# A relational graph network: window patterns by eight VectorE operations, one per tile, in place of one over all eight tiles

## The chip, the cores and the metric

One core of one Trainium2 chip runs the whole program. The metric is device time in microseconds, the median of several executions. One further execution was taken with the hardware profiler, and every time below that stands in a row is from it.

## The reference, cut to what matters

6250 nodes with 64 features, 200000 edges sorted by destination, 8 edge types. Two graph layers are computed; the second, the relation layer, is the one that the change touches.

```python
def _L1_gnn_ref(features, weight_r, src, dst, etype):
    deg = jax.ops.segment_sum(jnp.ones(dst.shape, dtype=features.dtype), dst, num_segments=N)
    hw = jnp.einsum('nd,rdf->rnf', features, weight_r)
    msg = hw[etype, src] / deg[dst][:, None]
    M = jax.ops.segment_sum(msg, dst, num_segments=N)
    updated = jax.nn.relu(0.2 * features + 0.8 * M)
    return jnp.where((deg > 0)[:, None], updated, features)

h = jnp.maximum(_layernorm(x), 0.0)
x = x + _L0_gnn_ref(h, src, dst, W1_1, W2_1, W1_2, W2_2)
h = jnp.maximum(_layernorm(x), 0.0)
x = x + _L1_gnn_ref(h, weight_r, src, dst, edge_type_8)
```

## The kernel before, in words

The program runs in stages, each a block in which every engine has its own instruction list and waits on semaphores. `prepare` and `build` sort the edges into tiles and build an adjacency matrix, `aggregate` and `convolve` (each run twice) are the first layer, `relation_table` multiplies the node features by the eight weights and writes the table `relation_rows` to memory, and `relate` sums over the edges. `relate` is about half of the time, and the change is in it.

`relate` sums the nodes in two ways at once. For the dense part it builds a count matrix for pairs of nodes: VectorE makes one-hot patterns of four pairs at a time (`batch`: one operation of line 1343, four "key" operations of line 1347), TensorE multiplies them (`build_pair`, L1440), ScalarE copies the result out of PSUM (L1254), TensorE multiplies it by the features (`use_slice`, L1453), VectorE takes the sums of a unit (`take_unit`, L1380), and TensorE weighs the units (L1480) once an iteration.

For the rest of the nodes the table's rows are fetched edge by edge. GpSimd issues one indirect DMA for each tile of 128 edges (`gathered_rows`, L1319): 8 tiles make a window (`GATHERS = 8`), 4 windows stand in the buffer at a time (`SLOTS = 4`), and 28 iterations of 4 windows make 112 windows and 896 gathers. The gather reads its 128 row numbers from the SBUF column `m.row_index[:, at:at + 1]`. TensorE opens a window with a matmul of zeros (L1463) and then adds a tile a step (`sum_tile`, L1468): gathered rows times a one-hot pattern that says to which of 128 nodes an edge belongs. That pattern, `window_hot`, is what the change touches. VectorE makes it for a whole window in `window_hots` (L1366) by comparing a row 0..127 with the eight values of each partition. At the window's end VectorE adds the bank to the sums (`add_window`, L1374).

The order of each engine's work is written out by hand. An iteration has 48 steps, and each step of TensorE is `build_pair`, `use_slice` and, in the first 8 of every 12 steps, `sum_tile`. VectorE makes a batch of patterns for every 4 steps, two batches ahead of their use, and after batch 2, 5, 8 and 11 calls `window_hots` for the next window. `window_hot` has two buffers. TensorE waits for two things at a window's first tile:

```python
t.wait_ge(hot_ready, SLOTS * i + (k + 1))
t.wait_ge(rows_in[k], 16 * GATHERS * i + 16 * GATHERS)
```

GpSimd waits only for the buffer of the window four back (`used`).

Of the kernel before, what the change touches and what calls it, by code (L numbers as in the profile page):

```python
# [26 lines left out]
P = 128  # L27
# [6 lines left out]
ALU = mybir.AluOpType  # L34
# [12 lines left out]
WIN = 128  # L47
# [75 lines left out]
def bcast(ap, axis, shape):  # L123
    return ap.unsqueeze(axis).broadcast_to(shape)
# [1046 lines left out]
GATHERS = 8  # L1171
SLOTS = 4
# [25 lines left out]
def relate(nc, z, m, d, sem):  # L1198
# [7 lines left out]
    hot_ready, used, added = (sem(f"relate_{n}") for n in ("hot", "used", "added"))  # L1206
# [15 lines left out]
    with ExitStack() as ctx:  # L1222
# [4 lines left out]
        hot = ctx.enter_context(nc.sbuf_tensor("window_hot", [P, 2, GATHERS, WIN], F32R))  # L1227
# [28 lines left out]
        with nc.Block() as block:  # L1256
# [67 lines left out]
            def _(v):  # L1324
# [10 lines left out]
                with v.Else():  # L1335
# [27 lines left out]

                    def window_hots(i, k):
                        v.wait_ge(used, SLOTS * i + (k + 1))
                        v.tensor_tensor(hot[:, k % 2, :, :], bcast(m.iota_row[:, 0:WIN], 1, [P, GATHERS, WIN]),  # L1366
                                        bcast(m.in_window[:, bass.ds(GATHERS * SLOTS * i + GATHERS * k, GATHERS)], 2,
                                              [P, GATHERS, WIN]), ALU.is_equal).then_inc(hot_ready, 1)

                    def add_window(i, k):  # L1370
                        v.wait_ge(used, SLOTS * i + (k + 3))
# [17 lines left out]
                    v.memset(sums[z.D:P, DCOL:DCOL + z.NP - z.DENSE], 0.0).then_inc(added, 1)  # L1389
                    v.sem_inc(weighted, 1)  # L1390
                    window_hots(0, 0)
                    with v.Fori(0, z.ITERS) as i:
                        for j in range(STEPS // BATCH):
                            copy_before(i, FIRST // BATCH + j)
                            batch(i, FIRST // BATCH + j)
                            if j % 2 == 0:
                                take_unit(i, j // 2)
                            if j % 3 == 2:
                                window_hots(i, j // 3 + 1)
                            if j in (3, 6, 9, 11):  # L1400
                                add_window(i, (j - 1) // 3)
# [231 lines left out]
```

## Time and profile before

| what | value |
|---|---|
| median of 3 runs | 2409.73 us (2408.09 to 2410.88) |
| the profiled execution | 2405.35 us, of which its span 2403.2 us |
| first gather issued, last one issued | 1151.0 us, 2349.6 us |
| first window opened, last one opened | 1171.5 us, 2351.4 us |

The span is what the engines' records cover; 2.2 us of the execution lie outside it. In the rows below PE is TensorE, DVE VectorE, ACT ScalarE, POOL GpSimd. The POOL record of a gather is the time that GpSimd takes to issue it, not the transfer. "<-issue" behind an idle time says that the trace shows no instruction whose end released the engine; a wait for a DMA of this kind appears so.

### The profile page before, as it was taken

What the parts mean: (1) busy time and instruction counts of PE and PEld (TensorE: products, weight loads), DVE (VectorE), ACT (ScalarE), POOL (GpSimd) and SP (SyncE); (2) the same over time, 40 slices, a digit from 0 to 9 for tenths busy, and PEclk for the clock granted to TensorE, in tenths of its full rate; (3) what the DMA queues carried; (4) which work ended last, traced back from release to release, by engine and by line L of the source; (5) the groups of instructions that cost most, each with busy time, mean ns of one, the idle gap of its engine ahead of it and who ended that gap; (6) DMA issues with size and microseconds to landing.
All of it is one profiled execution on the core that took longest, in us unless ns stands there. A gap on an engine that the chain in (4) does not pass through costs nothing.

```text
span 2403.2 us, 60612 instructions
## 1 busy us (share of the span) xinstructions
PE 2156.3 (90%) x22294; PEld 1719.0 (72%) x22294; DVE 1456.4 (61%) x3028; ACT 1506.3 (63%) x2395; POOL 1035.5 (43%) x958
## 2 busy tenths in 40 slices
PE   2788888879997999889799999999999999999997
PEld 1555555569996999833577777777777777777776
DVE  8899999931115000464766576666666667666663
ACT  0799797830003000023889898888888889898884
POOL 2122511000000000000677777777777777777770
PEclk9999999989996999755899999999999999999997
DMA  4345444479982999336211111111111111111111
GB/s 108 143 196 210 196 196 193 191 305 358 362 326 89 363 367 360 131 122 260 85 49 49 49 49 49 49 49 49 47 47 51 47 50 50 50 50 48 50 49 35
DMA packets 75050, 332.30 MB, mean 138 GB/s; under 512 B 26506, under 2 KB 28042, under 8 KB 62314
## 3 DMA queue, kind: packets, MB, share of 16 engines
q1 hardware_dynamic: 41694, 267.34, 28.9%
q0 software_dynamic: 30240, 61.99, 9.9%
q10 hardware_dynamic: 3036, 1.93, 0.4%
q8 instruction: 47, 0.77, 0.1%
q14 instruction: 33, 0.27, 0.0%
HBM read 223.61 MB, written 107.57 MB: 138 GB/s over the span
## 4 chain that ended last, share of the span: by engine, by line
PE 49%; issue 2%; DVE 0%; ACT 0%; DVEq 0%; ACTq 0%
PE pair_bank L1440 20%; PE general_turn_relation L1453 10%; PE unit_bank L1453 10%; PE window L1468 5%; PE general_acc_relation L1480 3%; PE window L1511 0%; PE unit_bank L1511 0%; PE window L1463 0%; DVE general_sums_relation L1387 0%; DVE general_hot_relation L1347 0%; DVE tile_base L1347 0%; DVE src_index L1343 0%; ACT pair_fields L1254 0%; DVE s L1415 0%; ACT general_place_relation L1298 0%
## 5 line engine op out<-in xcount | busy, mean ns | idle before, releaser
L1319 POOL DMA_INDIRECT gathered_rows<-relation_rows,row_index x896 | 926.9, 1034 | 1018.5 <-issue 1018.5
L1440 PE MATMUL pair_bank<-general_hot_relation,src_index 128*128 128x392 bf16 x1824 | 464.0, 337 | 10.9 <-DVE general_hot_relation L1347 9.9
L866 PE MATMUL sums<-parts,a_in 128*128 128x193 bf16 x4802 | 424.1, 250 | 35.1 <-DMA a_in<-adjacency 33.1
L866 PEld LDWEIGHTS sums<-parts,a_in 128*128 128x128 bf16 x4802 | 416.9, 142 | 42.5 <-DMA a_in<-adjacency 19.9
L1254 ACT CAST pair_fields<-pair_bank 128x784 f16<-128x784 f32 x456 | 347.1, 820 | 123.8 <-PE pair_bank L1440 119.9
L1254 ACT CAST s<-pair_bank 128x784 f16<-128x784 f32 x456 | 364.7, 812 | 34.7 <-PE pair_bank L1440 32.4
L596 ACT CAST a_buf<-pair 128x784 bf16<-128x784 f32 x392 | 317.9, 833 | 54.7 <-PE pair L555 43.6
L1254 ACT CAST unit_a<-pair_bank 128x784 f16<-128x784 f32 x456 | 347.2, 818 | 4.5 <-PE pair_bank L1440 0.7
L1347 DVE TENSOR_SCALAR general_hot_relation<-iota_pair,pair_keys 128x784 bf16<-128x784 f16 x912 | 325.9, 419 | 0.0
L1468 PE MATMUL window<-window_hot,gathered_rows 128*128 128x128 f32 x896 | 273.8, 306 | 45.6 <-issue 45.6
L501 DVE TENSOR_TENSOR low_hot_buf<-iota,fields_twice 128x2048 bf16<-128x2048 bf16 x196 | 239.0, 1219 | 18.6 <-PE pair L555 10.5
L540 PE MATMUL degree<-a_buf,ident 128*128 128x392 bf16 x784 | 199.0, 336 | 55.1 <-ACT a_buf L596 44.6
L1374 DVE TENSOR_TENSOR general_sums_relation<-window,general_sums_relation 128x156 f32 x112 | 35.9, 320 | 321.2 <-PE window L1468 313.5
L407 POOL DMA_INDIRECT pair_fields<-edge_fields,pair_row x49 | 102.3, 2088 | 296.0 <-PE general_turn_deg L534 131.8
L1440 PE MATMUL pair_bank<-tile_base,src_index 128*128 128x392 bf16 x912 | 228.6, 332 | 1.3 <-DVE tile_base L1347 0.7
L555 PEld LDWEIGHTS pair<-key_hot_buf,low_hot_buf 128*128 128x128 bf16 x3136 | 176.2, 99 | 68.8 <-DVE key_hot_buf L501 27.1
L555 PE MATMUL pair<-key_hot_buf,low_hot_buf 128*128 128x98 bf16 x3136 | 208.5, 209 | 7.7 <-DVE key_hot_buf L501 6.8
L1468 PEld LDWEIGHTS window<-window_hot,gathered_rows 128*128 128x128 f32 x896 | 170.3, 190 | 55.1 <-issue 54.6
L501 DVE TENSOR_TENSOR key_hot_buf<-iota,fields_twice 128x1568 bf16<-128x1568 bf16 x196 | 189.5, 967 | 0.0
L1039 ACT COPY uvt<-uv_turn 128x512 f32<-128x512 f32 (+1 forms) x28 | 14.9, 533 | 273.5 <-PE uv_turn L1020 272.8
L1343 DVE TENSOR_TENSOR src_index<-iota,pair_low 128x512 bf16<-128x512 bf16 x342 | 144.3, 422 | 63.1 <-PE pair_bank L1440 48.9
L1347 DVE TENSOR_SCALAR tile_base<-iota_pair,pair_keys 128x784 bf16<-128x784 f16 x456 | 161.5, 415 | 0.0
(207 smaller groups left out, 2765.3 us busy)
## 6 DMA issues: line engine op xcount, KB each, us to landing
a_in<-adjacency SPq DMA_DIRECT2D x98, 1568.0 KB, 8.4
adjacency<-a_buf SPq DMA_DIRECT2D x98, 784.0 KB, 3.3
relation_rows<-tab SPq DMA_DIRECT2D x7, 2048.0 KB, 6.5
gathered_rows<-relation_rows,row_index POOLq DMA_INDIRECT x896
relation_rows<-tab SPq DMA_DIRECT2D x7, 1536.0 KB, 5.3
edge_fields<-edge_field SPq DMA_DIRECT2D x1, 1568.0 KB, 7.0
out<-s SPq DMA_DIRECT2D x1, 1536.0 KB
pair_fields<-edge_fields,pair_row POOLq DMA_INDIRECT x49, 3.4
```

What stands on the lines that cost most here:

```text
L501: ins = v.tensor_tensor(hot[:, n % 2, :, :].rearrange("p j (w t) -> p j w t", t=2), bcast(m.iota16[:, 0:cols].rearrange("p (w t) -> p w t" ...
L540: mm = t.matmul(degree[:, 0:z.KEYS], m.ident16[:, :], a_buf[:, g % per_block, c * z.KEYS:(c + 1) * z.KEYS], start=(g == 0 and c == 0), sto ...
L555: mm = t.matmul(bank[g % 2][:, p // 4, col:col + z.PCOLS], low[:, k, j, :], keys[:, k, j, :], start=True, stop=True)
L596: a.copy(a_buf[:, q, :].rearrange("p (c k) -> p c k", c=2), bank[g % 2][:, :, 0:z.KEYS]).then_inc(copied, 1)
L866: mm = t.matmul(bank[u][:, 0:cols], a_in[:, u, k::z.NB], m.parts[:, k, :], start=(k == 0), stop=(k == z.NB - 1))
L1254: return copy(out, pair_bank[n % 2][:, :, 0:z.KEYS].rearrange("p c (k r) -> p c k r", r=z.R))
L1319: g.indirect_dma_start(rows[:, k, j, :], None, table, bass.IndirectOffsetOnAxis(ap=m.row_index[:, at:at + 1], axis=0)).then_inc(rows_in[k] ...
L1343: v.tensor_tensor(low[:, n % DEPTH, :, :].rearrange("p j (w t) -> p j w t", t=2), bcast(m.iota16[:, :].rearrange("p (w t) -> p w t", t=2), ...
L1347: ins = v.tensor_scalar(keys[n % DEPTH][:, j, :], m.iota_pair[:, :], m.pair_key[:, bass.ds(at + j, 1)], None, ALU.is_equal)
L1440: mm = t.matmul(pair_bank[n % 2][:, c, 0:z.KEYS], low[:, n // BATCH % DEPTH, n % BATCH, :], keys[n // BATCH % DEPTH][:, n % BATCH, c * z.K ...
L1453: mm = t.matmul(unit_bank[u % 2][:, 0:P], m.halves[:, k, :, :].rearrange("p k f -> p (k f)"), a_buf[u % 3][:, k, :], start=(k == 0), stop= ...
L1468: mm = t.matmul(window_bank[:, z.STEP * j:z.STEP * j + WIN], rows[:, k, j, :].bitcast(F32R), hot[:, k % 2, j, :], start=False, stop=(j == ...
```

## The change

Only `window_hots` changes. One comparison over 8 x 128 elements, whose second operand is a broadcast tensor, becomes eight comparisons over 128 elements each, whose second operand is one value per partition; the last of them signals `hot_ready`. The waits, the buffers and the place in VectorE's list stay.

```diff
 def window_hots(i, k):
     v.wait_ge(used, SLOTS * i + (k + 1))
-    v.tensor_tensor(hot[:, k % 2, :, :], bcast(m.iota_row[:, 0:WIN], 1, [P, GATHERS, WIN]),
-                    bcast(m.in_window[:, bass.ds(GATHERS * SLOTS * i + GATHERS * k, GATHERS)], 2,
-                          [P, GATHERS, WIN]), ALU.is_equal).then_inc(hot_ready, 1)
+    first = GATHERS * SLOTS * i + GATHERS * k
+    for g in range(GATHERS):
+        ins = v.tensor_scalar(hot[:, k % 2, g, :], m.iota_row[:, 0:WIN],
+                              m.in_window[:, bass.ds(first + g, 1)], None, ALU.is_equal)
+    ins.then_inc(hot_ready, 1)
```

VectorE's list where `window_hots` is called ahead of the loop, the difference of the two programs; the MEMSETs clear the sums:

```order
 L1343 TENSOR_TENSOR src_index<-iota,pair_low 128x512
 L1347 TENSOR_SCALAR tile_base<-iota_pair,pair_keys 128x784 x4
-L1388 MEMSET general_sums_relation 64x16
-L1389 MEMSET general_sums_relation 64x2752
-L1366 TENSOR_TENSOR window_hot<-iota_row,in_window 128x1024
-L1392 UNCONDITIONAL_BRANCH
-L1392 ISA
+L1390 MEMSET general_sums_relation 64x16
+L1391 MEMSET general_sums_relation 64x2752
+L1368 TENSOR_SCALAR window_hot<-iota_row,in_window 128x128 x8
+L1394 UNCONDITIONAL_BRANCH
+L1394 ISA
```

Nothing but the pattern's one operation has become eight; the lines behind it move by two numbers. Inside the loop, at the first of the four calls, VectorE's list reads so before (ISA and REGISTER_ALU are the sequencer's own, here the address that depends on the loop's count):

```order
L1380 TENSOR_SCALAR parts<-unit_bank,unscale 128x128
L1365 ISA
L1366 ISA
L1366 TENSOR_TENSOR window_hot<-iota_row,in_window 128x1024
L1341 REGISTER_ALU
L1343 ISA
L1343 TENSOR_TENSOR src_index<-iota,pair_low 128x512
L1347 ISA
L1347 TENSOR_SCALAR general_hot_relation<-iota_pair,pair_keys 128x784
```

and in the changed kernel, where the pair of L1368 rows stands eight times and the last of them is shown with what follows:

```order
L1368 ISA
L1368 TENSOR_SCALAR window_hot<-iota_row,in_window 128x128
L1341 REGISTER_ALU
L1343 ISA
L1343 TENSOR_TENSOR src_index<-iota,pair_low 128x512
L1347 ISA
L1347 TENSOR_SCALAR general_hot_relation<-iota_pair,pair_keys 128x784
```

What followed one operation and its address now follows eight pairs of them. The key operations of L1347 have the same form, an ISA row and a TENSOR_SCALAR, in both kernels. No instruction of another engine moves.

## Rows read from the trace of the kernel before

**Rows 1.** The page: engine totals; then groups by line (busy us, mean ns | idle before).

```profile
PE 2156.3 (90%) x22294; PEld 1719.0 (72%) x22294; DVE 1456.4 (61%) x3028; ACT 1506.3 (63%) x2395; POOL 1035.5 (43%) x958
...
L1319 POOL DMA_INDIRECT gathered_rows<-relation_rows,row_index x896 | 926.9, 1034 | 1018.5 <-issue 1018.5
...
L1347 DVE TENSOR_SCALAR general_hot_relation<-iota_pair,pair_keys 128x784 bf16<-128x784 f16 x912 | 325.9, 419 | 0.0
L1468 PE MATMUL window<-window_hot,gathered_rows 128*128 128x128 f32 x896 | 273.8, 306 | 45.6 <-issue 45.6
...
L1343 DVE TENSOR_TENSOR src_index<-iota,pair_low 128x512 bf16<-128x512 bf16 x342 | 144.3, 422 | 63.1 <-PE pair_bank L1440 48.9
```

**Rows 2.** Most of the loop: busy us and records of each engine, clock, DMA share, GB/s.

```profile
1361.00:2361.00 1000.00, 961.14 (x10354) 768.75 (x10352) 657.47 (x1722) 869.19 (x1147) 763.52 (x743) 1.00 0.19 49
```

**Rows 3.** Order of time, TensorE: the opening matmul of windows 0, 4, 28 and 32.

```profile
1171.55 0.23 PE L1463 MATMUL window<-zeros 128*128 128x156 bf16 x1
...
1212.04 0.23 PE L1463 MATMUL window<-zeros 128*128 128x156 bf16 x1
...
1467.18 0.23 PE L1463 MATMUL window<-zeros 128*128 128x156 bf16 x1
...
1509.28 0.23 PE L1463 MATMUL window<-zeros 128*128 128x156 bf16 x1
```

**Rows 4.** Order of time, TensorE: start, length, work, idle before.

```profile
1518.68 0.23 PE L1463 MATMUL window<-zeros 128*128 128x156 bf16 x1
1520.86 0.30 PE L1468 MATMUL window<-window_hot,gathered_rows 128*128 128x128 f32 x1 [1.95 <-issue]
```

**Rows 5.** The gathers' own row: shortest, median and longest ns.

```profile
L1319 POOL DMA_INDIRECT gathered_rows<-relation_rows,row_index x896: 940/947/4905, 1151.0 to 2349.6; - x180
```

**Rows 6.** Order of time, GpSimd: the gathers' issues.

```profile
1506.61 0.94 POOL L1319 DMA_INDIRECT gathered_rows<-relation_rows,row_index  x1 [0.30 <-issue]
...
1510.78 1.37 POOL L1319 DMA_INDIRECT gathered_rows<-relation_rows,row_index  x1 [0.30 <-issue]
1512.45 2.76 POOL L1319 DMA_INDIRECT gathered_rows<-relation_rows,row_index  x1 [0.30 <-issue]
...
1518.18 1.03 POOL L1319 DMA_INDIRECT gathered_rows<-relation_rows,row_index  x1 [0.30 <-issue]
1519.52 1.03 POOL L1319 DMA_INDIRECT gathered_rows<-relation_rows,row_index  x1 [0.31 <-issue]
```

**Rows 7.** Order of time, VectorE, in the same stretch.

```profile
1507.01 1.42 DVE L1347 TENSOR_SCALAR general_hot_relation<-iota_pair,pair_keys 128x784 bf16<-128x784 f16 x4
...
1510.61 1.41 DVE L1347 TENSOR_SCALAR tile_base<-iota_pair,pair_keys 128x784 bf16<-128x784 f16 x4
...
1512.20 1.21 DVE L1366 TENSOR_TENSOR window_hot<-iota_row,in_window 128x1024 fp32r<-128x1024 f32 x1
1513.34 0.41 DVE L1343 TENSOR_TENSOR src_index<-iota,pair_low 128x512 bf16<-128x512 bf16 x1
1513.67 1.42 DVE L1347 TENSOR_SCALAR general_hot_relation<-iota_pair,pair_keys 128x784 bf16<-128x784 f16 x4
...
1519.65 1.21 DVE L1366 TENSOR_TENSOR window_hot<-iota_row,in_window 128x1024 fp32r<-128x1024 f32 x1
```

**Rows 8.** Order of time, GpSimd: first and last of the long gathers.

```profile
1192.11 1.55 POOL L1319 DMA_INDIRECT gathered_rows<-relation_rows,row_index  x1 [0.30 <-issue]
...
2333.60 1.49 POOL L1319 DMA_INDIRECT gathered_rows<-relation_rows,row_index  x1 [0.30 <-issue]
```

**Rows 9.** VectorE's float32 operations at the program's start, in order of time.

```profile
5.04 0.28 DVE L170 TENSOR_SCALAR ident<-iota_row,iota_part 128x128 f32<-128x128 f32 x1
5.25 1.60 DVE L171 TENSOR_SCALAR ident<-iota_row,iota_part 128x128 bf16<-128x128 f32 x1
```

**Rows 10.** VectorE's groups by line and shape.

```profile
L1366 DVE TENSOR_TENSOR window_hot<-iota_row,in_window 128x1024 fp32r<-128x1024 f32 x113 | 137.4, 1216 | 0.0
...
L134 DVE TENSOR_SCALAR h<-h 128x3136 f32<-128x3136 f32 x1 | 1.8, 1794 | 0.0
```

## The prediction

> **What bounds the kernel now.** I read the page first. TensorE is busy for 90% of the span, so everything seems to hang on it; the one suspicious sign is the 45.6 us that it idles before L1468, the tile matmuls, released by "issue" [rows 1]. In the 1000 us of the loop TensorE is busy for 961 us, ScalarE for 869, GpSimd for 764 and VectorE for 657, at a full granted clock [rows 2]. None of these shares says who sets the pace; the order of time does.
>
> Window 0 opens at 1171.55 and window 4, one iteration later, at 1212.04: 40.49 us for an iteration in which the gathered rows were there [rows 3]. Windows 28 and 32 open 42.10 us apart [rows 3], and over all 112 windows, from 1171.5 to 2351.4, the mean is 10.63 us a window or 42.5 an iteration. So TensorE loses about 2 us an iteration, some 56 us over the 28. Where: window 33 opens at 1518.68 and its first tile starts at 1520.86, after 1.95 us idle [rows 4]. The eighth gather of that window left GpSimd at 1518.18 + 1.03 = 1519.21 [rows 6], 1.65 us before that matmul. Wherever TensorE stalls at a window's first tile, the distance is this 1.6 to 1.8 us, while VectorE's pattern for window 33 had been ready at 1513.4 [rows 7]. GpSimd itself is never held back: each of the gathers shown starts 0.30 us after the one before it ended [rows 6]. From 1151.0 to 2350.6 it issues 896 gathers [rows 5], 1199.6 us of which 926.9 are busy [rows 1], and the rest is just those 0.30 us, 896 times. That is 1.339 us a gather, 10.71 a window, slower than TensorE's 10.1. The bound of the stage is GpSimd's issuing.
>
> A gather takes 0.940 us at best, 0.947 in the median and 1.034 in the mean [rows 1, 5]. The mean's excess is 0.094 x 896 = 84 us. One slow gather at the start (4.905 [rows 5]) is 4 us of it; 80 us fall in the loop. What makes them is seen beside VectorE. The gather at 1512.45 takes 2.76 us [rows 6]: the pattern operation runs from 1512.20 to 1513.41, over the gather's start [rows 7]. The gather at 1519.52 takes 1.03 [rows 6]: here the pattern operation starts 0.13 us after it [rows 7]. So a gather that starts while the pattern operation runs is held until that ends and then takes another 0.8 us; one that has started is not. I went through all gathers with this rule: 41 were so held, from the one at 1192.11 (1.55 us) to that at 2333.60 (1.49) [rows 8], with 32 us of excess together, 0.79 each. The other 48 us belong to the 342 chains of four key operations (one L1343 operation heads each [rows 1]), 0.14 us a chain, mostly as 1.03 in place of 0.94, at worst as 1.37 [rows 6] under the chain of 1510.61 [rows 7].
>
> **The change, part by part.** It removes 113 operations of 1.216 us [rows 10]. With them go the 41 holds: 32 us off GpSimd's issuing, because the second tensor operand is gone.
>
> It adds 904 operations of 128 float32 elements with a scalar per partition. The nearest row is the same operation on the same row of numbers at the program's start, 0.28 us long, the next starting 0.21 us after it [rows 9]. The long form, 3136 elements, takes 1.794 us [rows 10], 0.57 ns an element, where the pattern operation (1.216 us for 1024, 1.19 ns) takes twice that. Eight at 0.21 make a chain of 1.75 us to its last end. The other bound is the pitch of the key operations, which have the sequencer's row between them as these have: (1.42 - 0.42) / 3 = 0.334 us [rows 1, 7], so 8 x 0.334 = 2.7 us. I take 1.75, since the key operations carry 784 elements.
>
> For VectorE that is 0.5 us more a window (at most 1.5). It is hidden: VectorE is busy for 66% of the loop [rows 2], 7.0 of 10.6 us a window, and 8.5 at the upper bound leaves 2 us. The pattern made at 1512.20 is first needed after 1518.68 [rows 4, 7], 6.5 us later. Queued behind it are the next batch's L1343 and L1347 operations, for whom TensorE waits; they are made eight steps ahead, and eight steps of TensorE last over 6 us (12 steps a window of 10). If that cover were gone, each microsecond would cost 112 us.
>
> What the new chain does to gathers is the term that matters. Key chains are scalar operations on a fast float16 form, and the trace has no chain of short float32 ones beside gathers. By length, 0.14 x 1.75 / 1.42 = 0.17 us a window, 19 us in all. By the length of a single operation, since a gather may be let go at the end of an operation and not of the chain, 0.14 x 0.21 / 0.334 = 0.09, 10 us. I take 0.14, as a chain of keys: 16 us. Bounds: nothing at all (0 us), if the short operations do not touch GpSimd; and 0.14 x 2.7 / 1.42 = 0.27 a window, 30 us.
>
> The Trainium skill speaks against this change. Its page "SBUF — State Buffer", section "Who interferes with whom", says that a scalar operation in a two-port mode locks GpSimd out of the port pair that descriptor generation writes through, and that a tensor_tensor with two SBUF inputs takes only the read side, which descriptor generation is inferred not to need. By that the removed operation would cost nothing and the new chain be pure loss, +10 to +30 us. The trace disagrees on the first half: the gather at 1512.45 was held by just such an operation [rows 6, 7], as an indirect gather also reads its row numbers from SBUF.
>
> Sum: -32 + 16 = -16 us on GpSimd's issuing. It passes on in full, for GpSimd stays the bound: 1199.6 - 16 = 1183.6 us for 112 windows is 42.3 an iteration, above TensorE's 40.49. The profiled execution took 2405.35, its span 2403.2; the changed one would take 2389.3. The median of the runs shown is 4.4 us above the profiled execution, so I predict 2393 us. Own range of this case: -32 + 0 and -32 + 30, or 2378 to 2408.
>
> **The rivals.**
> *The chain holds a gather to its end (slower).* Eight operations back to back may leave GpSimd no gap. For: the gather at 1512.45 ended at 1515.21, 0.12 us after the end of the key chain (1515.09), after it had already been freed at 1513.41 [rows 6, 7]. Against: the gather at 1506.61 took 0.94 with keys running from 1507.01 on [rows 6, 7], and 0.14 us a chain could not be, if chains of 1.42 us held each gather to the end. Price: a gather comes every 1.34 us, the first to fall into a chain of 1.75 waits for 1.75 - 0.67 = 1.08 us on average, 112 x 1.08 = 121, less 32: +89, 2499 us. It decides from 32 / 112 = 0.29 us a window; at 0.14 it is half way there.
> *Equal exchange.* The new chain costs about 0.29 us a window, because short operations come more often and each catches a gather. For: twice as many operation ends as in a key chain. -32 + 32: 2410 us.
> *No touch at all.* The output is of another float32 kind than L134's, and if that keeps the short operation at the slower 1.19 ns an element it may, with a single tensor operand, leave GpSimd alone: -32 us, 2378 us. It would be seen as operations longer by 128 x 0.6 ns = 0.08 us, 0.36 in all, and a chain of 8 x 0.29 = 2.3 us, hidden as above.
>
> **How the numbers follow.** My forecast 0.57; no touch 0.09; equal exchange 0.14; the chain holds gathers 0.20, where half of it lies at a part of the price, from 2415 up. The range from 2377 to 2415 holds the first three and leaves out the last. A measurement of this kernel tells about 0.2%, 5 us, from no change. Faster: the first case but for its upper edge, and the second, 0.63. Same: equal exchange and that edge, 0.16. Slower: 0.21.
>
> **What the changed profile would show.** L1368 with 904 operations of about 0.28 us, starting 0.21 apart. The gathers' mean down from 1034 to about 1016 ns, with none of the 1.5 and 1.8 us kind beside `window_hot`, and GpSimd's last gather some 16 us earlier. TensorE's idle time before L1468 down from 45.6 to about 30 us, and no new idle time before L1440. I am wrong if gathers that start in the new chain take 2 us, or if L1368's pitch is above 0.4 us and TensorE begins to wait for patterns.

## The result, and the profile after

The changed kernel takes 2379.86 us (median of 4 runs, 2375.97 to 2382.56) beside 2408.91 us of the kernel before in the same runs: a ratio of 0.9881, 95% interval 0.9858 to 0.9903. The forecast was 2393 us, or 0.993. The direction and the range held; the gain is 29 us where 17 were forecast. The same kernel run twice more, on other occasions, gave 0.9856 (0.9824 to 0.9888) and 0.9872 (0.9853 to 0.9891). The profiled execution of the changed kernel has a span of 2380.4 us.

The page of the changed kernel: engine totals, then groups by line (busy us, mean ns | idle before).

```profile
PE 2154.4 (91%) x22294; PEld 1719.0 (72%) x22294; DVE 1505.0 (63%) x3819; ACT 1506.5 (63%) x2395; POOL 1007.9 (42%) x958
...
L1319 POOL DMA_INDIRECT gathered_rows<-relation_rows,row_index x896 | 899.2, 1004 | 1022.7 <-issue 1022.7
...
L1470 PE MATMUL window<-window_hot,gathered_rows 128*128 128x128 f32 x896 | 273.8, 306 | 22.6 <-issue 22.6
...
L1368 DVE TENSOR_SCALAR window_hot<-iota_row,in_window 128x128 fp32r<-128x128 f32 x904 | 189.7, 296 | 0.1
```

VectorE does 49 us more and the kernel is faster, because GpSimd's gathers are quicker: 1004 ns in the mean in place of 1034, 30 ns x 896 = 27 us, and TensorE waits 22.6 us at the tile matmuls in place of 45.6 [rows 1].

The same 1000 us of the loop as in [rows 2], and the gathers' own row as in [rows 5]:

```profile
1361.00:2361.00 1000.00, 976.17 (x10509) 785.89 (x10507) 705.02 (x2397) 877.07 (x1163) 740.62 (x742) 0.99 0.19 49
```

```profile
L1319 POOL DMA_INDIRECT gathered_rows<-relation_rows,row_index x896: 940/952/4607, 1155.5 to 2326.4; - x180
```

GpSimd issues from 1155.5 to 2327.4, 1171.9 us in place of 1199.6: 27.7 less. The span shrank by 22.8 only, since in this execution the stages ahead, which the change does not touch, ended 4.5 us later.

VectorE in order of time in the changed kernel, at one of the windows, and GpSimd beside it:

```profile
1425.55 1.65 DVE L1368 TENSOR_SCALAR window_hot<-iota_row,in_window 128x128 fp32r<-128x128 f32 x8
1427.11 0.42 DVE L1343 TENSOR_TENSOR src_index<-iota,pair_low 128x512 bf16<-128x512 bf16 x1
1427.44 1.42 DVE L1347 TENSOR_SCALAR general_hot_relation<-iota_pair,pair_keys 128x784 bf16<-128x784 f16 x4
```

```profile
1424.49 1.03 POOL L1319 DMA_INDIRECT gathered_rows<-relation_rows,row_index  x1 [0.30 <-issue]
1425.83 1.01 POOL L1319 DMA_INDIRECT gathered_rows<-relation_rows,row_index  x1 [0.30 <-issue]
1427.14 1.85 POOL L1319 DMA_INDIRECT gathered_rows<-relation_rows,row_index  x1 [0.30 <-issue]
```

The eight last 1.65 us to their last end, a start each 0.195 us. The gather at 1425.83 starts inside the chain, in the second of the eight, and takes 1.01 us. It ends at 1426.84, and 0.82 us before that, at 1426.02, the second operation ended (1425.55 + 0.195 + 0.28): it was held to the end of one operation and not of the chain. Gathers that started 0.2 to 0.3 us into the old operation took 1.8 to 2.8 us. The next one, at 1427.14, starts in the last of the eight, as L1343 has just begun at 1427.11, and takes 1.85.

I sorted each kernel's gathers by what VectorE was running when they started, and added up what they took beyond 0.94 us (their excess). The records of two operations in a row overlap by about 0.08 us; "pattern, then L1343" are the gathers that started while both ran. These sums of the records carry the study:

| excess of the gathers, us | all | pattern | pattern, then L1343 | keys L1347 | L1343 |
|---|---|---|---|---|---|
| before | 84.6 | 32.9 | 6.5 | 36.0 | 3.5 |
| changed | 56.9 | 6.6 | 8.8 | 32.1 | 4.2 |
| changed, second time | 58.0 | 6.3 | 9.3 | 32.4 | 4.7 |
| changed, third time | 51.3 | 7.6 | 2.8 | 30.9 | 4.0 |
| no pattern in the loop | 43.6 | 0 | 0 | 31.5 | 5.1 |

The three profiles of the changed kernel show that one execution differs from the next by up to 7 us in this sum, so each row is known no better than that. The third column is a place of its own: 34 gathers of the kernel before started there, and 27 of them were held until 0.82 us after the end of L1343. One of them, VectorE and GpSimd, behind the pattern operation of 1258.01, which ends at 1259.22:

```profile
1259.14 0.41 DVE L1343 TENSOR_TENSOR src_index<-iota,pair_low 128x512 bf16<-128x512 bf16 x1
```

```profile
1259.19 1.18 POOL L1319 DMA_INDIRECT gathered_rows<-relation_rows,row_index  x1 [0.30 <-issue]
```

### The profile page after: what moved, and what is told of

It is laid out like the page before. It is cut to its first block, busy times and chain, and to the rows that moved or that the text cites. A ratio compares the mean times of both kernels' runs of the same rounds, so it can differ in the third digit from the quotient of the medians.

```text
span 2380.4 us, 62187 instructions
## 1 busy us (share of the span) xinstructions
PE 2154.4 (91%) x22294; PEld 1719.0 (72%) x22294; DVE 1505.0 (63%) x3819; ACT 1506.5 (63%) x2395; POOL 1007.9 (42%) x958
## 4 chain that ended last, share of the span: by engine, by line
PE 50%; issue 1%; DVE 0%; ACT 0%; DVEq 0%; ACTq 0%
PE pair_bank L1442 21%; PE general_turn_relation L1455 10%; PE unit_bank L1455 10%; PE window L1470 5%; PE general_acc_relation L1482 3%; PE window L1513 0%; PE unit_bank L1513 0%; PE window L1465 0%; DVE general_sums_relation L1389 0%; DVE general_hot_relation L1347 0%; DVE tile_base L1347 0%; DVE src_index L1343 0%; ACT pair_fields L1254 0%; DVE s L1417 0%; ACT general_place_relation L1298 0%
## 5 line engine op out<-in xcount | busy, mean ns | idle before, releaser
L1319 POOL DMA_INDIRECT gathered_rows<-relation_rows,row_index x896 | 899.2, 1004 | 1022.7 <-issue 1022.7
L1442 PE MATMUL pair_bank<-general_hot_relation,src_index 128*128 128x392 bf16 x1824 | 463.8, 336 | 10.7 <-DVE general_hot_relation L1347 9.9
L1347 DVE TENSOR_SCALAR general_hot_relation<-iota_pair,pair_keys 128x784 bf16<-128x784 f16 x912 | 329.9, 423 | 0.0
L1470 PE MATMUL window<-window_hot,gathered_rows 128*128 128x128 f32 x896 | 273.8, 306 | 22.6 <-issue 22.6
L1442 PE MATMUL pair_bank<-tile_base,src_index 128*128 128x392 bf16 x912 | 229.9, 334 | 0.6 <-DVE tile_base L1347 0.4
L1368 DVE TENSOR_SCALAR window_hot<-iota_row,in_window 128x128 fp32r<-128x128 f32 x904 | 189.7, 296 | 0.1
L1343 DVE TENSOR_TENSOR src_index<-iota,pair_low 128x512 bf16<-128x512 bf16 x342 | 144.2, 422 | 41.7 <-PE pair_bank L1442 26.9
```

The lines of the kernel that those rows point to most:

```text
L1319: g.indirect_dma_start(rows[:, k, j, :], None, table, bass.IndirectOffsetOnAxis(ap=m.row_index[:, at:at + 1], axis=0)).then_inc(rows_in[k] ...
L1347: ins = v.tensor_scalar(keys[n % DEPTH][:, j, :], m.iota_pair[:, :], m.pair_key[:, bass.ds(at + j, 1)], None, ALU.is_equal)
L1368: ins = v.tensor_scalar(hot[:, k % 2, g, :], m.iota_row[:, 0:WIN], m.in_window[:, bass.ds(first + g, 1)], None, ALU.is_equal)
L1442: mm = t.matmul(pair_bank[n % 2][:, c, 0:z.KEYS], low[:, n // BATCH % DEPTH, n % BATCH, :], keys[n // BATCH % DEPTH][:, n % BATCH, c * z.K ...
L1470: mm = t.matmul(window_bank[:, z.STEP * j:z.STEP * j + WIN], rows[:, k, j, :].bitcast(F32R), hot[:, k % 2, j, :], start=False, stop=(j == ...
```

## The experiments

Two theories. A, the prediction's: the bound is GpSimd's issuing, and the removed operation held gathers because it has two tensor operands in SBUF. B: what counts is how long one operation lasts, and any form cut in eight would do. Against both stands C: VectorE's time or something else moved TensorE.

**No pattern in the loop (few).** The in-loop chain is cut to one element, and both buffers are filled once ahead of the loop (not shown in the cut), so the kernel leaves out the right patterns.

```diff
-for g in range(GATHERS):
-    ins = v.tensor_scalar(hot[:, k % 2, g, :], m.iota_row[:, 0:WIN], m.in_window[:, bass.ds(first + g, 1)], ...)
+ins = v.tensor_scalar(hot[:, k % 2, 0, 0:1], m.iota_row[:, 0:1], m.in_window[:, bass.ds(first, 1)], ...)
```

> Leaves out the window patterns inside the loop: both buffers are filled once ahead of it, and each call makes a single element, so the sums are those of wrong patterns. It gives the floor of what any cheaper pattern can reach. If holds by the pattern operation were the cost and GpSimd's issuing the bound: the 33 us of holds and the 7 us inside the chain are gone, and with no pattern ahead of L1343 the 9 us of holds there too; 84.6 - 33 = 52 us of excess or a little less, last gather 33 to 40 us earlier than before, so about 2370 us. If VectorE's time were the cost, the gain would be the pattern's 1.2 us of VectorE a window and nothing would show in the gathers.

Measured 0.985 of before (0.982 to 0.9881), 2371.3 us, with 43.6 us of excess. TensorE's matmul row in it:

```profile
L1477 PE MATMUL window<-window_hot,gathered_rows 128*128 128x128 f32 x896 | 273.9, 306 | 10.2 <-issue 10.1
```

So the pattern operation of before cost GpSimd 84.6 - 43.6 = 41 us, and the chain of eight costs 8 to 14 (51.3, 56.9 and 58.0 less 43.6). The 41 are from one profile of each; the run times say 1.5% or 36 us, between 29 and 43. VectorE is busy for only 586 us of the same 1000 in this loop, yet against the changed kernel little is left to win: TensorE waits for 10 us at the tile matmuls. This alone does not rule C out, since VectorE's time went with the pattern; the next run and ts_twice do.

**Eight operations with the old operand (tt8).** This separates A from B.

```diff
-ins = v.tensor_scalar(hot[:, k % 2, g, :], m.iota_row[:, 0:WIN],
-                      m.in_window[:, bass.ds(first + g, 1)], None, ALU.is_equal)
+ins = v.tensor_tensor(hot[:, k % 2, g, :], m.iota_row[:, 0:WIN],
+                      m.in_window[:, bass.ds(first + g, 1)].broadcast_to([P, WIN]), ALU.is_equal)
```

> Eight operations a window as in the change, but with the tensor operand of before (two SBUF tensors). If the length of the single operation was the cost (a gather is held to the end of the running operation): holds of at most 0.27 us, mean 0.13, on some 140 to 170 gathers, 18 to 22 us in place of 33: about 2397 us. If it is the second tensor operand itself, and operations back to back leave no gap: gathers held to the end of a chain of about 2.1 us, 112 x 1.4 = 157 us in place of 33: above 2500 us.

Measured 1.0156 of before (1.0115 to 1.0196), 2448 us: cutting the operation without changing its form makes the kernel slower. The page's rows for gathers and tile matmuls, then one chain of VectorE and the gather in it:

```profile
L1319 POOL DMA_INDIRECT gathered_rows<-relation_rows,row_index x896 | 965.8, 1078 | 1025.5 <-issue 1025.5
...
L1471 PE MATMUL window<-window_hot,gathered_rows 128*128 128x128 f32 x896 | 273.7, 305 | 81.2 <-issue 81.2
```

```profile
1405.07 1.69 DVE L1368 TENSOR_TENSOR window_hot<-iota_row,in_window 128x128 fp32r<-128x128 f32 x8
```

```profile
1405.94 1.64 POOL L1319 DMA_INDIRECT gathered_rows<-relation_rows,row_index  x1 [0.30 <-issue]
```

The chain is as long as the changed kernel's (1.69 and 1.65 us), an operation as long (280 ns in the median), and a gather that starts with three of the eight still to come is held to the end of the whole chain: 1405.07 + 1.69 = 1406.76, plus 0.82 is 1407.58, its end. It is the rule: of the 83 gathers that were held in a chain, one got in at the end of an operation inside it, and in the changed kernel 51 of the 57 that were held ahead of the last operation did. Gathers that started in a pattern operation lost 77.8 us. B falls, and C with it, since VectorE is as busy with these eight (193.0 us) as with the changed kernel's (189.7). The price is below the 2500 us that I gave this case, since I let every window catch a gather, and many pass it: a gather that starts just ahead of the chain isn't held, and 46 that started in it weren't either.

What in the form does it, this run does not say. A two-tensor operation also needs more time an element (1.19 ns for the old operation against 0.73 ns in ts_long below), so a longer pause inside the 0.20 us from one start to the next could be what lets a gather in; no run separates the two.

**The old operation twice (tt_twice).** A first copy goes to a buffer that nothing reads (its own wait is left out of the cut).

```diff
+v.tensor_tensor(other[:, :, :], <the same operands>, ALU.is_equal).then_inc(own, 1)
 v.tensor_tensor(hot[:, k % 2, :, :], <the same operands>, ALU.is_equal).then_inc(hot_ready, 1)
```

> The kernel before, with the pattern operation made a second time into a buffer that nothing reads (the sums are unchanged). If it holds gathers for its whole length and they get in between the two: holds twice as many, +33 us, about 2442 us. If a gather is held over both: a chain of 2.35 us, 112 x (2.35 - 0.67) = 188 in place of 33, about 2560 us. If the pattern operation were not what GpSimd waits for: no change, 2409.

Measured 1.0291 (1.0259 to 1.0322), 2479 us, excess 161.1 us: 76.5 more for one more operation, between the two expectations. VectorE and GpSimd at one window:

```profile
1445.26 1.21 DVE L1369 TENSOR_TENSOR window_other<-iota_row,in_window 128x1024 fp32r<-128x1024 f32 x1
1446.39 1.21 DVE L1372 TENSOR_TENSOR window_hot<-iota_row,in_window 128x1024 fp32r<-128x1024 f32 x1
```

```profile
1446.44 1.98 POOL L1321 DMA_INDIRECT gathered_rows<-relation_rows,row_index  x1 [0.30 <-issue]
```

The gather starts as one operation hands over to the other, and is held over the whole of the second: 1447.60 + 0.82 = 1448.42. Gathers that started so, within 0.08 us, lost 45 us of the 161.1; those that started earlier in the first operation lost 65, those later in the second 5. But a gather can also get in between the two. VectorE and GpSimd at another window:

```profile
1198.27 1.21 DVE L1369 TENSOR_TENSOR window_other<-iota_row,in_window 128x1024 fp32r<-128x1024 f32 x1
```

```profile
1198.47 1.83 POOL L1321 DMA_INDIRECT gathered_rows<-relation_rows,row_index  x1 [0.30 <-issue]
```

It ends at 1200.30, 0.82 us behind the end of the first (1199.48), although the second started at 1199.40. Of 65 gathers that started ahead of the second operation, 38 were let in like this, 24 were held over both, and 3 were not held. So the barrier that tt8 shows for short two-tensor operations is not one for long ones; the runs do not show why.

**The new chain twice (ts_twice).** The first goes to a buffer that nothing reads.

```diff
+for g in range(GATHERS):
+    ins = v.tensor_scalar(other[:, g, :], m.iota_row[:, 0:WIN], m.in_window[:, bass.ds(first + g, 1)], ...)
+ins.then_inc(own, 1)
 for g in range(GATHERS):
     ins = v.tensor_scalar(hot[:, k % 2, g, :], m.iota_row[:, 0:WIN], m.in_window[:, bass.ds(first + g, 1)], ...)
```

> The changed kernel, with the chain of eight made a second time into a buffer that nothing reads (the sums are unchanged): a chain of 16 and 3.2 us. If short scalar operations let a gather in at the end of each: 0.05 us times 1.2 gathers a window more, +7 us on the changed kernel, about 2387 us. If they cost as the key chains do, 0.14 us for 1.4 us: +16 us, 2396. If VectorE becomes the bound (7.4 + 1.6 = 9.0 us of 10.4 a window), more than that, and TensorE would wait at L1440.

Measured 0.9915 (0.9881 to 0.9949), 2389.8 us, and 63.4 us of excess: 5 to 12 more than the three profiles of the changed kernel, for another chain of 1.6 us. Doubling the old operation cost 76 us. VectorE did not become the bound, and C has nothing left to stand on.

**One long scalar operation (ts_long).**

```diff
-for g in range(GATHERS):
-    ins = v.tensor_scalar(hot[:, k % 2, g, :], m.iota_row[:, 0:WIN], m.in_window[:, bass.ds(first + g, 1)], ...)
+ins = v.tensor_scalar(<hot as 2 x 512>, bcast(m.iota_row[:, :], 1, [P, 2, BANK]), m.in_window[:, bass.ds(first, 1)], ...)
```

> One scalar operation over 1024 elements a window in place of eight over 128: it compares all eight tiles with one value per partition, so the patterns and the sums are wrong. It asks whether the one operand or the short length saved the holds. If a gather is let in although a scalar operation runs: some 0.05 us a hit, holds gone, 2370 to 2378. If it is held to the operation's end whatever the form: an operation of about 0.6 us (1024 x 0.57 ns) holds half of the gathers' starts, 112 x 0.45 x 0.3 = 15 us, about 2388.

Measured 0.9857 (0.9811 to 0.9902), 2378.4 us, excess 54.8. In time it is the first expectation, in the gathers the second: 36 of them started in it and lost 11.5 us, 0.32 each. VectorE and GpSimd at one of them:

```profile
1434.45 0.75 DVE L1367 TENSOR_SCALAR window_hot<-iota_row,in_window 128x1024 fp32r<-128x1024 f32 x1
1435.93 0.43 DVE L1343 TENSOR_TENSOR src_index<-iota,pair_low 128x512 bf16<-128x512 bf16 x1 [0.73 <-PE pair_bank L1442]
```

```profile
1434.99 1.02 POOL L1319 DMA_INDIRECT gathered_rows<-relation_rows,row_index  x1 [0.30 <-issue]
```

1434.45 + 0.75 = 1435.20, and 0.82 later, at 1436.01, the gather is through: the same 0.82 as in the two runs above. So a scalar operation holds a gather too, to its own end: 30 of the 36 ended so, with 4.8 us. Behind this one VectorE was idle for 0.73 us. In the other 6 L1343 followed at once, and they were held on through it, some through the keys too, for 6.7 us: a two-tensor operation right behind holds the gather on, as it does behind the last of the eight in the changed kernel. What sets the forms apart is seen within the chains of eight, in the counts under tt8. The single operation is shorter than before (0.745 us for 1.216) and costs as little as the eight, 11.5 us beside 6.6 + 8.8; it could not make the right patterns, though.

**What stands next to the chain (keys_first, in_batch).** The 8.8 us "pattern, then L1343" looked like the next thing to win.

```diff
 # keys_first: inside batch
-v.tensor_tensor(low...)                                  # L1343
 for j in range(BATCH):
     ins = v.tensor_scalar(keys...)                       # L1347
-ins.then_inc(batch_made, 1)
+v.tensor_tensor(low...).then_inc(batch_made, 1)
```

> The changed kernel with the order inside a batch turned round: four key operations (L1347) first, then the two-tensor operation of L1343. In the changed kernel 14 gathers started in the last pattern operation with L1343 right behind it and lost 0.63 us each, 9 us. If a two-tensor operation behind the chain is what holds them, these go, and L1343 is followed by something else: up to 9 us faster than the changed kernel, about 2370. Rival: L1343 comes at the same rate and simply holds other gathers, behind the keys: no difference, 2380.

```diff
 # in_batch: L1343, then the chain of eight, then the keys
 v.tensor_tensor(low...)
+if window is not None:
+    window_hots(i, window)
 for j in range(BATCH):
     ins = v.tensor_scalar(keys...)
```

> The changed kernel with the chain of eight made inside the batch, between L1343 and the four key operations, in place of behind the batch. Nothing with two tensor operands then follows the chain; L1343 stands ahead of it. The keys of one batch in three come 1.6 us later, covered by the eight steps they are made ahead. If what follows the chain costs the 9 us: about 2370. Rival: a gather that starts in L1343 is then held on into the chain, and nothing is gained: 2380.

Both theories of mine missed. keys_first gave 1.0009 of before (0.9988 to 1.003), 87.5 us of excess: the whole gain is gone. in_batch gave 0.9931 (0.9906 to 0.9956), 67.1 us. VectorE and GpSimd in keys_first:

```profile
1400.13 1.65 DVE L1368 TENSOR_SCALAR window_hot<-iota_row,in_window 128x128 fp32r<-128x128 f32 x8
1401.70 1.42 DVE L1344 TENSOR_SCALAR general_hot_relation<-iota_pair,pair_keys 128x784 bf16<-128x784 f16 x4
```

```profile
1401.34 1.90 POOL L1319 DMA_INDIRECT gathered_rows<-relation_rows,row_index  x1 [0.30 <-issue]
```

The gather ends at 1403.24, 0.12 us behind the last key (1403.12). The keys held it: it ended 1.46 us behind the end of the pattern chain, and in the changed kernel gathers that started at that place of the chain ended 0.62 us behind it or earlier. In this order the pattern costs what the old operation did: 29.1 us of gathers that started in the chain and 11.2 at its seam with the keys, and 30 of them, with 35.0 us, ended behind the keys. In the changed kernel L1343 stands between, which costs some holds and saves more. This is the first rival's mechanism, a chain that holds gathers to its end, in a place where the changed kernel does not have it. How much it costs is another matter. In in_batch the keys follow the chain just as closely, yet only 26 gathers with 15.3 us went beyond the chain's end: what counts beside the order is how many gathers happen to start there, and no run here controls that.

The Trainium skill's page "SBUF — State Buffer", section "A bandwidth-pool intuition that's wrong (but worth ruling out)", tells of such a stall: a DMA whose descriptors GpSimd could not write while a VectorE operation held the port pair that both share was blocked until that operation's end and about 115 ns more. By that, the trace agrees in the length: 0.12 us, seen also behind the chain of 1510.61 (1512.02, the gather's end 1512.15 [rows 6, 7]). The trace does not show which port it is.

**Two more orders (unit_behind, split_keys), with the changed kernel beside them.**

```diff
 # unit_behind: in the loop over j
-if j % 2 == 0: take_unit(i, j // 2)
 if j % 3 == 2: window_hots(i, j // 3 + 1)
+if j % 2 == 0: take_unit(i, j // 2)
```

> The changed kernel with take_unit (L1382, one operation that reads PSUM) called behind window_hots in place of ahead of it, which puts it between the chain and the next L1343 after two of the four calls of an iteration. If L1343 right behind the chain costs its 9 us by holding the gathers that start in the chain's last operation, about half of that is saved: 4 us faster than the changed kernel. Rival, after the two runs that moved things next to the chain: a key chain that now runs straight into the pattern chain makes longer chains of scalar operations, and gathers are held in them: 5 to 15 us slower than the changed kernel.

```diff
 # split_keys: L1343 behind the second key of four
-v.tensor_tensor(low...)
 for j in range(BATCH):
+    if j == 2:
+        v.tensor_tensor(low...)
     ins = v.tensor_scalar(keys...)
```

> The changed kernel with L1343 in the middle of a batch's four key operations. No chain of keys is longer than two then, and the pattern chain is followed by two keys. If gathers are held to the end of a chain of key operations, the 32 us that gathers lose in them fall, to about half, but TensorE's own pace of 40.5 us an iteration leaves at most 8 us to win: about 2371. If a pattern chain that runs straight into keys is what costs, as in the run with keys first, it shows here too, by half: some 15 us slower than the changed kernel.

> The changed kernel once more, on the same chip and beside the same runs of the kernel before as the three others: 0.985 to 0.991 of the kernel before.

> The changed kernel again, beside the two others: 0.985 to 0.99 of the kernel before.

unit_behind gave 0.9878 (0.9857 to 0.99), the changed kernel beside it 0.9872 (0.9853 to 0.9891): no difference that these rounds tell. Its profile has 53.1 us of excess; the changed kernel's three have 56.9, 58.0 and 51.3, so the place of `take_unit` moves less than one execution differs from the next. The losses only changed places: no gather started at the chain's seam with L1343, and 6.6 us were lost by gathers that started in `take_unit`, 0.2 in the changed kernel. split_keys gave 0.9931 (0.9913 to 0.9949), about 14 us slower than the changed kernel, as the second half of its expectation said; gathers that started in keys lost 32.2 us as ever, so the halves did not free them, and 12.1 us came at the seam of the pattern chain and the keys. The two repeats of the changed kernel lie in what was expected. No version beat the changed kernel.

## Why the prediction was right in direction and short in size

- **GpSimd's issuing is the bound.** Right. In each of the profiles the time from the first gather to the last is the excess and 1115 us (1199.6 us with 84.6, 1171.9 with 56.9, 1238.6 with 123.6 in tt8, 1158.5 with 43.6 in few), so GpSimd waited for nothing else, and TensorE's waits go with it: 45.6, 22.6, 81.2 and 10.1 us.
- **The second tensor operand is what held the gathers.** Right in what it picks out, shown by tt8 against the changed kernel: same count, same length, 280 ns an operation, one 1.6% slower and one 1.2% faster than before. The reason was incomplete: scalar operations hold a gather as well, but in a chain of them mostly to the end of the one that runs.
- **"With them go the 41 holds: 32 us off GpSimd's issuing."** This is the step that was mis-sized. Against the kernel without any pattern the operation cost 41 us (36 by the run times). The 41 holds that I counted are the gathers that started well inside it, and they lost what I said, 32 us. I left out those that started in its last 0.08 us, as L1343 began, and put their 6.5 us down to the key chains: 32.9 + 6.5 = 39.4 in the table. The "other 48 us" of the prediction were so not all the keys', and a key chain costs 36.0 / 342 = 0.105 us, not 0.14.
- **The new chain's price, 16 us.** By starts it is 6.6 in the chain and 8.8 at its seam with L1343, 15.4; against the floor it is 13.3, 14.4 and 7.7 by three profiles. The total is near 16, but by luck: I had worked it out for gathers held in the chain alone, where it is 6.6 (the length of one operation, which gave 10, was the better measure), and had no term for the seam.
- **Together** it is -39.4 + 15.4 = -24.0 by starts, and 3.9 us less at the keys, for which I had no term; with small differences elsewhere that is the -27.7 us on GpSimd where -32 + 16 = -16 was forecast. Why the keys' part fell was not traced, and 3.9 us is less than one execution differs from the next.
- **It passes on in full.** Right for the profile: 27.7 us less of issuing, 27.7 less from first gather to last. It would not have gone on for long: without any pattern TensorE waits only 10 us at the tile matmuls.
- **VectorE's cover.** Right: 1.65 us a chain for 1.75 forecast, no new wait before L1442, busy for 705 us of 1000 [rows 2 for before].
- **The rivals.** That the chain holds a gather to its end did not happen here, but it is real: it took the whole gain away in keys_first. The rival that the new operation does not touch gathers at all came nearer in its number, 2378 us for 2380 measured, but not in its mechanism: the short operations took 0.28 us and not 0.36, and 57 gathers were held ahead of the last of the eight.
- **What was weighed against the change** was an inference of the Trainium skill's page "SBUF — State Buffer", section "Who interferes with whom", that a two-tensor operation leaves descriptor generation alone. By it the change would have cost 10 to 30 us; the measured -29, and tt8's 1.0156, decide against it for gathers that read their row numbers from SBUF. The same section also says, and the prediction left it out, that a VectorE operation with two SBUF inputs contends with a GpSimd instruction that reads SBUF. By that rule the direction of these runs comes out; that it is the gather's reading which is held, no trace here shows.

## What to carry to other kernels

When GpSimd issues indirect DMAs back to back and the consumer waits for them, look at each long issue and at what VectorE runs as it starts: the operand form of a VectorE operation can matter more than its time, and here more VectorE work made the kernel faster. Try one tensor operand and a scalar per partition, and try the order too: all three orders of this kernel with keys right behind the pattern chain were 14 to 36 us slower than the one with L1343 between. To size what an operation costs another engine, take it out altogether once, and look also at what starts as it ends; the holds that were counted under it gave 32 of 41 us here.

## What the runs showed of the hardware that was not expected

A gather that is held by one of these operations and gets in behind it ends 0.82 us after that operation's end (1.64, 1.98 and 1.02 us in the rows of tt8, tt_twice and ts_long), while an undisturbed one takes 0.94 us. In a chain of eight scalar operations 51 of the 57 gathers held ahead of the last got in at the end of an operation inside the chain; in a chain of eight two-tensor operations of the same length and pace 1 of 83 did, yet between two long ones 38 of 65. An operation that follows at once can hold a gather on: L1343 behind the last pattern operation, and keys behind the chain, to 0.12 us after the last of them. So the price of a chain depends on what stands next to it. It is 8 to 14 us with L1343 behind, and 24 to 44 with keys behind (67.1 and 87.5 less 43.6, the floor of the order with L1343 behind, since it was not measured for the other orders).
